# Moving f32 transposes of a gated recurrence among the rows of a matmul stream

## What was changed

In the slots of stage 0, the two transposes back of the second half (`g_tr_out(t - 1, 0, 1)` and `(t - 1, 1, 1)`) stood together ahead of the second layer, with the store; now they stand after its first and after its second row, and the store after the second. The four transposes in of the next group stood one after each row; now two stand after the third row and two after the fourth. The normalization of the second token tile (`g_norm(t, 1)`) moves from the second row to the third.

```diff
                         if stage == 0:
-                            if at == -1 and 1 <= t <= NG:
-                                g_tr_out(t - 1, 0, 1)
-                                g_tr_out(t - 1, 1, 1)
-                                g_store(t - 1)
-                            if live and at == 0:
+                            if at in (0, 1) and 1 <= t <= NG:
+                                g_tr_out(t - 1, at, 1)
+                                if at == 1:
+                                    g_store(t - 1)
+                            if live and at == 2:
                                 g_tr_in(t, 0, 0)
-                            if live and at == 1:
                                 g_tr_in(t, 0, 1)
                                 g_norm(t, 1)
-                            if live and at == 2:
+                            if live and at == 3:
                                 g_tr_in(t, 1, 0)
-                            if live and at == 3:
                                 g_tr_in(t, 1, 1)
                             if at == 3 and t + 1 < NG:
                                 g_load(t + 1)
```

## What the kernel has to compute

```python
def bitlinear(x, w, b):
    xq = act_quant(rmsnorm(x))          # int8 levels per row
    wq = weight_quant(w)                # ternary
    return einsum('bsd,fd->bsf', xq, wq) + b
def ffn(x):  return bitlinear(gelu(bitlinear(x, w1, b1)), w2, b2)
def attn(x):
    rt = sigmoid(einsum('bsd,hd->bsh', x, Wa) + ba)
    it = sigmoid(einsum('bsd,hd->bsh', x, Wx) + bx)
    a = exp(-C * softplus(-Lam) * rt)
    b = sqrt(1.0 - a * a) * (it * x)
    return scan(h -> a_t * h + b_t)     # along the sequence
x = x + 0.5 * ffn(layernorm(x))
x = x + attn(layernorm(x))
x = x + 0.5 * ffn(layernorm(x))
```

## Where the time went without the edit

| what | value |
|---|---|
| median time of 3 runs | 4537.24 us |
| the profiled execution's own time | 4535.1 us |
| its span, slowest core | 4533.6 us |
| spans of the 8 cores | 4527.5 to 4533.6 us |
| mean granted TensorE clock, each core | 0.998 |
| TensorE matmul busy | 4318.2 us (95%) |
| VectorE busy | 2991.0 us (66%) |
| ScalarE busy | 2632.2 us (58%) |
| TensorE's share of the chain that ended last | 91% |

### One profiled run, no edit

One profiled execution on the slowest core, in us unless ns is written; L12 is line 12 of the kernel. 1 busy time (PEld: TensorE's weight loads), 2 busy tenths in 40 slices (PEclk: granted clock), 3 DMA queues, 4 the chain that ended last, 5 costly groups with the idle time before them and its releaser, 6 DMA issues.

```text
span 4533.6 us, 67965 instructions; the slowest of 8 cores (4527.5 to 4533.6 us)
## 1 busy us (share of the span) xinstructions
PE 4318.2 (95%) x24455; PEld 2293.7 (51%) x24455; DVE 2991.0 (66%) x4045; ACT 2632.2 (58%) x2885; POOL 772.4 (17%) x1413
## 2 busy tenths in 40 slices
PE   1489999999999999999999999999999999999999
PEld 0245555555555555555555555555555554444444
DVE  4656676666766666666766666666676666666664
ACT  4445656665665666666665656656666654444443
POOL 0111111111111111111111111111111111111111
PEclk9999999999999999999999999999999999999999
DMA  8432222222222222222222222222222211111110
GB/s 271 152 108 75 84 89 88 92 86 89 98 85 98 98 93 94 84 84 84 94 84 94 84 100 87 91 96 96 94 91 84 84 66 43 38 38 38 38 38 29
DMA packets 106781, 391.95 MB, mean 86 GB/s; under 512 B 11064, under 2 KB 11216, under 8 KB 106320
## 3 DMA queue, kind: packets, MB, share of 16 engines
q1 hardware_dynamic: 106448, 387.60, 25.1%
HBM read 282.70 MB, written 104.86 MB: 85 GB/s over the span
## 4 chain that ended last, share of the span: by engine, by line
PE 91%; DVE 3%; issue 2%; DMA 2%; ACT 2%; SPq 1%; DVEq 0%; ACTq 0%
PE f_po L523 38%; PE f_pm L444 37%; PE aux L659 10%; PE aux L422 3%; DMA p_ring<-L_ffn_w 1%; PE aux L636 1%; ACT f_q2T L428 1%; PE aux L728 1%; DVE f_h L457 1%; SPq L61 1%; DVE g_xg L735 0%; PE p_q L211 0%; DVE p_t L205 0%; DMA f_b1c<-L_ffn_b 0%; DVE f_col L467 0%
## 5 line engine op out<-in xcount | busy, mean ns | idle before, releaser
L444 PE MATMUL f_pm<-w1T,f_q1T 128*128 128x512 fp8e4 x8192 | 1838.6, 380 | 4.8 <-DVE f_h L457 3.6
L523 PE MATMUL f_po<-w2T,f_q2T 128*128 128x512 fp8e4 x8192 | 1836.6, 379 | 1.8 <-ACT f_q2T L428 1.8
L444 PEld LDWEIGHTS f_pm<-w1T,f_q1T 128*128 128x128 f16 x8192 | 792.7, 98 | 909.4 <-issue 16.3
L523 PEld LDWEIGHTS f_po<-w2T,f_q2T 128*128 128x128 f16 x8192 | 798.5, 98 | 895.9 <-issue 1.9
L462 ACT ACTIVATE f_h<-f_h 128x1024 f32<-128x1024 f32 x512 | 541.2, 1057 | 907.4 <-DVE f_h L457 890.1
L457 DVE SCALAR_TENSOR_TENSOR f_h<-f_pm,f_col,f_b1c 128x1024 f32<-128x1024 f32 x512 | 655.0, 1279 | 326.1 <-PE f_pm L444 278.2
L467 DVE TENSOR_REDUCE f_col<-f_h 128x1 f32<-128x1024 f32 x512 | 621.5, 1214 | 16.6 <-ACT f_h L462 0.5
L390 POOL TENSOR_TENSOR f_xb<-f_xb,f_b2c 128x1024 f32<-128x1024 f32 x128 | 301.8, 2358 | 1087.6 <-DVE f_xc L387 1026.3
L474 ACT ACTIVATE f_sqj<-f_h 128x2048 bf16<-128x2048 f32 x256 | 485.6, 1897 | 0.1
L428 ACT CAST f_q2T<-aux 128x2048 f16<-128x2048 int8 x256 | 472.9, 1848 | 7.8 <-PE aux L422 7.8
L659 PE MATMUL aux<-g_xnB,g_w 128*128 128x256 bf16 x4096 | 468.0, 273 | 1.7
(11 more groups left out here) (86 smaller groups left out, 2946.2 us busy)
## 6 DMA issues: line engine op xcount, KB each, us to landing
g_w<-wg SPq DMA_DIRECT2D x256, 512.0 KB, 3.6
f_xb<-L_attn_x SPq DMA_DIRECT2D x64, 512.0 KB, 3.5
xs<-f_xb SPq DMA_DIRECT2D x64, 512.0 KB, 2.6
g_xg<-xs SPq DMA_DIRECT2D x32, 1024.0 KB, 5.0
xs<-g_xg SPq DMA_DIRECT2D x32, 1024.0 KB, 4.3
f_xb<-xs SPq DMA_DIRECT2D x64, 512.0 KB, 3.8
y<-f_xb SPq DMA_DIRECT2D x64, 512.0 KB, 2.6
p_ring<-L_ffn_w SPq DMA_DIRECT2D x62, 512.0 KB, 9.0
```

Source lines behind the costliest of these rows:

```text
L444: a = put("tensor", lambda t, k=k, hf=hf, o=o: t.matmul(pm[i][:, hf * 512:(hf + 1) * 512], q1T[n % 2][:, k * 128:(k + 1) * 128], w1T[:, o: ...
L523: a = put("tensor", lambda t, fc=fc, h=h: t.matmul(po[:, h * 512:(h + 1) * 512], q2T[:, fc * 128:(fc + 1) * 128], w2T[:, fc * D + h * 512: ...
```

## Timing with the edit

Faster: a run takes 1.2% less time than it did.

The changed kernel takes 4482.11 and 4482.51 us; before it was 4535.36 to 4537.24 us. The ratio is 0.988, 95% interval 0.9852 to 0.9909: about 1.2% faster. (In some runs of either kernel, and of the experiments, the cores of one die, at times of both, show a lower TensorE clock and the time is longer; these runs, which lift the median of four to 4636.84 us here, are left out of every comparison.)

What follows compares the result with a forecast made beforehand. The prediction took the kernel as bound by TensorE, busy for 95% of the span. Two excesses, 32 x 1.63 = 52 us, would give 4485; keeping 46 us for small new waits, it forecast 4491 us, range 4477 to 4530.

Steps and rivals of the forecast that it cites:

- both excesses: Ahead of the second layer (0.82 us) and between its rows one and two (0.81): both should go, 32 x 1.63 = 52 us.
- waits alone understate it: Ahead of the second layer: the 0.82 us over is the eviction wait, 22.1 us in all, with its restart.
- small new waits: Second add behind four quantizations on VectorE, paired transposes in needing both buffers: small waits expected, so 46 us kept of 52.
- The strongest way to the other side: At rows two and three, pairs wait for VectorE's add or normalization: 2.5 us in each of 32 slots, about 4565 us.

## Afterwards

### Why the prediction was right

**The main cause.** The kernel got 1.2% faster because TensorE no longer waits for the two PSUM buffers that all transposes share. In the 32 slots in which the transposes back of the second half stand, it waited in three places: the second transpose back for ScalarE's eviction of the byte transposes (32 times), and the next tile's byte transposes and the first transpose in for VectorE's adds (26 and 31 times). In the kernel before these waits were 22.1 + 7.2 + 6.6 = 35.9 us; in the changed kernel all three are zero. The proof is the kernel before with nothing moved, but with the two transposes back writing a first-layer buffer that stands empty there: 4482.44 us in one run, against 4482.11 and 4482.51 us for the changed kernel and 4535 to 4537 us before.

**That both excesses go: right.** The prediction summed 0.82 us ahead of the second layer and 0.81 us behind its first row to 1.63 us in each of 32 slots, 52 us. The slot went from 33.03 to 31.36 us, which is 1.67, and the span fell by 53.0 us. (The 0.82 is short by 0.02: the last group of the first layer was counted at 3.47 us, the length of a second-layer row behind a wait, where such groups take 3.45.)

**That waits alone understate it: right.** The waits sum to 35.9 us and the gain is 53. The rest is the restart after each wait: four f32 transposes take 0.44 us in a running stream and 0.63 us behind a wait, four byte transposes 0.22 and 0.38. That is 0.19 us behind 32 and behind 31 waits and 0.16 behind 26, 16 us in all, and 35.9 + 16 = 52 of the 53. The prediction had this in its sum, since it took the time between the ends and starts of rows and not the listed waits. The timeline of TensorE in the kernel before shows where the restart lies (start us, us, engine, line, operation, tiles, shapes, count, idle before it):

```profile
2058.99 0.60 PE L728 MATMUL aux<-ident_f,g_xnT 128*128 128x128 f32 x4
2060.24 0.63 PE L728 MATMUL aux<-ident_f,g_xnT 128*128 128x128 f32 x4 [0.65 <-ACT f_q2T L428]
2060.71 3.62 PE L523 MATMUL f_po<-w2T,f_q2T 128*128 128x512 fp8e4 x16
```

In a running stream the next piece starts 0.44 us after four transposes started, though their record lasts 0.60: the last 0.16 us overlap with it. A listed wait counts only from the end of that record, 2058.99 + 0.60 = 2059.59, so the 0.16 us of lost overlap come on top of its 0.65; the four transposes behind it take 0.03 more until the row starts (2060.71 - 2060.24 = 0.47 against 0.44).

**That small new waits would take 6 us back: wrong, and the term that was mis-sized.** It kept 46 of the 52 us and forecast 4491; the new waits measured 0. The margins are read from the timelines of the changed kernel, ScalarE, VectorE and TensorE (columns as above). They give an instruction's own start; the chain starts a piece where the one before it ends, 0.16 us later.

```profile
2033.41 1.85 ACT L428 CAST f_q2T<-aux 128x2048 f16<-128x2048 int8 x1
...
2038.65 0.99 ACT L428 CAST f_q1T<-aux 128x1024 f16<-128x1024 int8 x1
```
```profile
2039.51 2.73 DVE L492 TENSOR_SCALAR f_q<-f_h,f_col 128x1024 int8<-128x1024 f32 x4
2042.43 0.69 DVE L735 TENSOR_TENSOR g_xg<-aux,g_xg 128x512 f32<-128x512 f32 x1 [0.19 <-PE aux L728]
...
2047.52 0.80 DVE L627 TENSOR_SCALAR g_xn<-g_xg,g_col 128x1024 f32<-128x1024 f32 x1
```
```profile
2037.83 0.61 PE L728 MATMUL aux<-ident_f,g_xnT 128*128 128x128 f32 x4
...
2041.72 0.60 PE L728 MATMUL aux<-ident_f,g_xnT 128*128 128x128 f32 x4
...
2045.61 1.04 PE L636 MATMUL aux<-ident_f,g_xn 128*128 128x128 f32 x8
...
2049.94 1.04 PE L636 MATMUL aux<-ident_f,g_xn 128*128 128x128 f32 x8
```

- The first transpose back starts at 2037.83 in the buffer that ScalarE left at 2033.41 + 1.85 = 2035.26: 2.6 us to spare.
- The second starts at 2041.72 in the buffer left at 2038.65 + 0.99 = 2039.64: 2.1 us to spare.
- The second add, which was feared behind the four quantizations, had to wait 0.19 us for TensorE itself, and is done at 2043.12; the pair that needs its buffer starts at 2045.61, 2.5 us later.
- The normalization between the pairs is done at 2048.32, and the second pair starts at 2049.94: 1.6 us to spare.

**The strongest way to the other side** (the pairs wait for the add or the normalization, 4565 us) did not happen, by those margins of 2.5 and 1.6 us. The price that the prediction put on such waits, 2.5 us in each slot, stands in no row of the trace.

**Neither half does it alone.** With the transposes back moved and the transposes in left one to a row, the kernel took 4530 to 4532 us (ratio 0.9981, 0.9964 to 0.9999): the first transpose in then comes third after row one and waits 42.4 us in all for an eviction on ScalarE that ends about 5.3 us after the second layer's start. With the transposes in paired and those back left, it took 4521 to 4524 us (0.9966, 0.9953 to 0.998): only the last of the three waits went. Each half alone took 4 and 14 us off the span, both in one kernel 53. Moving the transposes in is what empties rows one and two. And with both transposes back after row one in the changed kernel, 43.8 us of waits came back and the kernel took 4531 to 4534 us: in this part of the slot the two transposes back must stand a row apart while they use the shared buffers, and another place alone is not enough.

**Pairing in itself brings nothing.** The transposes in show 66.3 us of TensorE busy in the changed kernel and 77.7 before, which looks like a gain of 11 us. The kernel that keeps them one to a row and only uses the other buffer shows 77.0 and spans the same: the ends of groups overlap the rows behind them, and a pair has one such overlap in place of two.

The Trainium skill, page "Perfetto Trace Analysis", section "Optimization Strategy", says that a gap that comes back again and again on the engine that should be saturated can mean that there isn't enough SBUF or PSUM for the next tile. This trace agrees (32 waits of 0.7 us on average for one buffer, gone with another buffer); but it also shows that the same two buffers suffice once their users come in another order.

### What to carry to other kernels

Where buffers rotate in program order, write down for each user when the content before it is evicted and when the engine will ask for it; put a stretch of other work, here one matmul row of 3.45 us, between users whose evictor is late in its own queue, or give the late one a buffer that stands empty at that point. Size such a stall from the times between the work around it, not from the listed waits alone: here the restarts were nearly a third of the loss. Before moving one user, check where the rotation puts the next one, since half of a move can turn one wait into another of the same size.

### What the runs showed that was not expected

A wait of 0.2 us costs nearly as much again in restarting TensorE: behind a wait four f32 transposes take 0.63 us in place of 0.44, four byte transposes 0.38 in place of 0.22. The two short waits, 7.2 and 6.6 us in all, so stood for about 10 us more (0.16 behind each of 26 and 0.19 behind each of 31).

The store of the finished group is issued 23.9 us after the slot's start in the changed kernel (2043.50 against 2019.61) and was at 21.0 us before (2065.42 against 2044.45). These 2.9 us later cost nothing that the chain or the waits of TensorE show.
